# A vision-transformer tower: both images of a pair packed by one copy on 84 partitions, every shift hopped by DMA

**Trace summary.** How to read it: one execution, slowest core, us unless ns; L and a number is a source line. 1 busy time by engine, 2 the same in 40 slices (tenths; PEclk the granted TensorE clock), 3 DMA queues, 4 the chain that set the end, 5 groups by cost and what they waited for, 6 DMA issues and landing times.

```text
span 277.3 us, 5544 instructions; the slowest of 8 cores (272.6 to 277.3 us)
## 1 busy us (share of the span) xinstructions
PE 241.9 (87%) x2151; PEld 180.1 (65%) x2151; DVE 159.9 (58%) x408; ACT 129.3 (47%) x248; POOL 145.0 (52%) x131
## 2 busy tenths in 40 slices
PE   7859756988957895999799999699999989999995
PEld 6657436864843584687657776567687767767673
DVE  3143783454443376457556767439758786958063
ACT  2220211244143332458325583466548679587712
POOL 0331974963967829966618805974434420442421
PEclk9968967859986799599759999959999999999999
DMA  6839916049549376038200260013000100101011
GB/s 127 137 69 124 94 42 115 2 112 118 59 98 117 54 153 69 0 76 124 51 2 0 59 125 2 4 27 89 4 2 0 31 0 2 31 1 33 2 29 29
DMA packets 15896, 15.36 MB, mean 55 GB/s; under 512 B 1256, under 2 KB 14800, under 8 KB 15870
## 3 DMA queue, kind: packets, MB, share of 16 engines
q1 hardware_dynamic: 15332, 14.08, 30.9%
q10 hardware_dynamic: 538, 0.93, 1.7%
HBM read 8.62 MB, written 1.61 MB: 37 GB/s over the span
## 4 chain that ended last, share of the span: by engine, by line
PE 31%; POOL 28%; issue 18%; DMA 10%; DVE 5%; ACT 4%; SPq 3%; POOLq 0%; DVEq 0%; ACTq 0%
POOL x_stage L196 12%; POOL x_pack L196 8%; DMA pixels<-in_x 7%; PE bank L767 5%; PE bank L671 4%; DMA x_pack<-x_stage 4%; PE bank L785 3%; POOL rstd L284 3%; PE bank L769 2%; PE bank L702 2%; POOL x_tok L296 2%; POOL x_tok L293 2%; PE bank L818 2%; PE bank L739 2%; PE bank L836 2%
## 5 line engine op out<-in xcount | busy, mean ns | idle before, releaser
L532 DVE TENSOR_REDUCE row_max<-bank 100x2 fp32r<-100x394 f32 (+1 forms) x128 | 68.5, 561 | 37.5 <-PE bank L739 36.6
L394 ACT ACTIVATE probs<-bank 100x396 f32<-100x396 f32 (+1 forms) x128 | 59.7, 499 | 47.4 <-PE bank L769 46.6
L767 PE MATMUL bank<-q_hl,k_hi 32*100 32x198 f32 (+1 forms) x256 | 48.1, 304 | 3.6 <-POOL k_lo L319 2.3
L196 POOL COPY x_pack<-pixels 42x980 f32<-42x980 f32 x16 | 31.4, 1964 | 37.1 <-DMA pixels<-in_x 17.7
L671 PE MATMUL bank<-wtok_sb,x_pack 126*100 126x128 f32 (+1 forms) x320 | 44.0, 296 | 7.7 <-DMA x_pack<-x_stage 6.5
L284 POOL TENSOR_TENSOR rstd<-var,neg_half 100x4 f32<-100x4 f32 (+1 forms) x18 | 17.1, 949 | 59.3 <-DVE var L490 54.4
L671 PEld LDWEIGHTS bank<-wtok_sb,x_pack 126*100 126x100 f32 (+1 forms) x320 | 40.6, 184 | 10.8 <-issue 7.1
L196 POOL COPY x_stage<-pixels 42x980 f32<-42x980 f32 (+1 forms) x28 | 47.0, 1707 | 0.0
L739 PE MATMUL bank<-k_hi,q_hl 32*98 32x198 f32 (+1 forms) x256 | 42.5, 309 | 4.3 <-DVE row_max L532 2.1
L767 PEld LDWEIGHTS bank<-q_hl,k_hi 32*100 32x100 f32 (+1 forms) x256 | 32.2, 170 | 18.5 <-issue 8.9
L769 PE MATMUL bank<-q_max,k_lo 32*100 32x198 f32 (+1 forms) x256 | 41.9, 263 | 0.0
(11 more groups left out here) (64 smaller groups left out, 345.1 us busy)
## 6 DMA issues: line engine op xcount, KB each, us to landing
pixels<-in_x SPq DMA_DIRECT2D x48, 150.1 KB
x_pack<-x_stage SPq DMA_DIRECT2D x7, 324.0 KB
x_pack<-x_stage SPq DMA_DIRECT2D x7, 259.2 KB
out<-out_sb SPq DMA_DIRECT2D x7, 100.0 KB
out<-out_sb SPq DMA_DIRECT2D x7, 96.0 KB
x_pack<-x_stage SPq DMA_DIRECT2D x2, 160.8 KB
qkv_sb<-in_qkv_weights ACTq DMA_DIRECT2D x1, 320.0 KB, 12.0
wtok_sb<-in_wtok ACTq DMA_DIRECT2D x1, 315.0 KB
```

The source lines that it names most:

```text
L196: return copy(into, pixels[n % 2][:, m, :].rearrange("p (g q) -> p q g", q=PATCH)[:, s::SHIFTS, :])
L394: nc.scalar.activation(probs[m][0:KEYS[kt], kt, j, :], ST[u % 2][0:KEYS[kt], 0:G * W], ACT.Exp, scale=DK ** -0.5).then_inc(exp_ready, 1)
L532: nc.vector.reduce_max(row_max[m][0:rows, qt, 32 * j + DK:32 * j + DK + G], SA[u % 2][0:rows, 0:G * W].rearrange("p (g t) -> p g t", g=G)[ ...
L767: mm(ST[u % 2][0:rows, c], k_hi[n % NQ][r, m, g, t0:t0 + rows], q_hl[n % NQ][r, m, g, :], start=True, stop=False)
```

**Timings so far.**

| | before |
|---|---|
| time, median of 2 runs | 282.22 us (281.61 to 282.83) |
| time of the profiled execution | 279.12 us |
| its span, slowest core (core 4) | 277.3 us |
| TensorE (PE) busy | 241.9 us, 87% |
| VectorE (DVE) busy | 159.9 us, 58% |
| GpSimd (POOL) busy | 145.0 us, 52% |
| ScalarE (ACT) busy | 129.3 us, 47% |
| mean granted TensorE clock, 8 cores | 0.888 to 0.907 of full speed |
| DMA | 15.36 MB, mean 55 GB/s |

**Reference program.**

```python
# x: (128, 3, 196, 196); 14x14 patches of 14x14 pixels; 8 heads of 16; model width 128
patches = img.reshape(B, 3, 14, 14, 14, 14).transpose(0, 2, 4, 1, 3, 5).reshape(B, 196, 588)
h = concatenate([token, patches @ W.T + b], axis=1) + pos            # (B, 197, 128)
h = h + attention(layernorm(h)) @ out_w.T                             # softmax over 197 keys
h = h + ffn(layernorm(h))                     # tril(W1), exact gelu, tril(W2), with biases
```

**Change tried.** Both images of a pair now lie on one set of 84 partitions of `pixels` and `x_stage`, so that one copy packs a shift of both. For pair 0 the second image starts at partition 64, and its images are still packed one by one. All three shifts go to `x_stage` and are moved by DMA, one transfer for each shift and image. Pair 0 is packed by VectorE (shifts 0 and 1) and ScalarE (shift 2), and its hops are issued on ScalarE's queue. Pair 1 is packed by ScalarE, VectorE and GpSimd, one shift each. The weights are requested on SyncE's queue behind the pixels of pair 0, and pair 1's pixels right behind them. The epsilon of the layer norm is added from a tile. The orders of all engines are rewritten to fit; the fill matmuls of the start are 59 in place of 60 and placed anew, and a pair of them is added at the end.

```diff
-        pixels = [sb(f"pixels{p}", [ROWS, 2, GRID * IMG]) for p in range(2)]
-        x_stage = sb("x_stage", [ROWS, SHIFTS - 1, STEPS, GROUPS])
-        x_pack = [sb(f"x_pack{p}", [SHIFTS * ROWS, STEPS, GROUPS]) for p in range(2)]
+        pixels = [sb(f"pixels{p}", [HIGH + ROWS, GRID * IMG]) for p in range(2)]
+        x_stage = sb("x_stage", [HIGH + ROWS, SHIFTS, STEPS, W])
+        x_pack = [sb(f"x_pack{p}", [SHIFTS * ROWS, 2, STEPS, W]) for p in range(2)]
...
+        def rows_of(n, m):
+
+            first = (HIGH if n == 0 else ROWS) * (m or 0)
+            return slice(first, first + (2 * ROWS if m is None else ROWS))
+
+        def pack_part(copy, n, s, m=None):
+
+            r = rows_of(n, m)
+            return copy(x_stage[r, s, 0:steps(s), 1:SEQ],
+                        pixels[n % 2][r, :].rearrange("p (g q) -> p q g", q=PATCH)[:, s::SHIFTS, :])
+
+        def hop_part(queue, n, s, m):
+
+            return queue.dma_start(x_pack[n % 2][ROWS * s:ROWS * (s + 1), m, 0:steps(s), :],
+                                   x_stage[rows_of(n, m), s, 0:steps(s), :])
...
+            def hop(n, s):
+
+                if n == 1:
+                    sp.wait_ge(half_set, 1)
+                    sp.wait_ge(second_packed[s], 1)
+                else:
+                    sp.wait_ge(packed, SHIFTS * (n - 2) + s + 1)
+                upto(sp, tok_done, ln_count(n - 1))
+                for m in range(2):
+                    hop_part(sp, n, s, m).then_inc(hops_in[n % 2], 16)
...
-            load(0, 0); load(0, 1); hop_first(0); hop_first(1); load(1, 0); load(1, 1); load(2, 0); hop(1); load(2, 1)
-            hop(2); load(3, 0); load(3, 1); load(4, 0); hop(3); load(4, 1); load(5, 0); load_ffn(); hop(4); load(5, 1)
...
+            load(0, 0); load(0, 1); load_place(); load_embedding(); load_qkv(); load(1, 0); load(1, 1); load(2, 0)
+            hop(1, 0); hop(1, 1); hop(1, 2); load(2, 1); load(3, 0); load(3, 1); hop(2, 0); hop(2, 1); hop(2, 2)
...
+            def pack(n, s):
+
+                if s == 0:
+                    for m in range(2):
+                        pool.wait_ge(pixels_in[n % 2][m], 16 * C * (n // 2 + 1))
+                    pool.wait_ge(hops_in[(n - 1) % 2], 32 * SHIFTS * (n // 2))
+                pack_part(nc.gpsimd.tensor_copy, n, s).then_inc(packed, 1)
...
-            pack_first(0); pack_first(1); inverse_deviation(0, 0, 0); pack(1, 0); inverse_deviation(0, 0, 1)
-            pack(1, 1); low_part_of_k(0, 0, 0); low_part_of_k(0, 1, 0); low_part_of_k(0, 0, 1); pack(2, 0); pack(2, 1)
...
+            inverse_deviation(0, 0, 0); inverse_deviation(0, 0, 1); low_part_of_k(0, 0, 0); pack_second()
+            low_part_of_k(0, 1, 0); pack(2, 0); pack(2, 1); inverse_deviation(0, 1); normalise(0, 1)
...
-            act.dma_start(wtok_sb[:], wtok).then_inc(wtok_in, 16)
...
+            def hop_first(m):
+
+                act.wait_ge(half_set, 1)
+                for s in range(SHIFTS):
+                    act.wait_ge(first_packed[m][s], 1)
+                    hop_part(act, 0, s, m).then_inc(first_hop[m], 16)
...
+            pack_first(0); hop_first(0); pack_first(1); hop_first(1); keep_xhat(0, 0); q_high(0, 0, 0)
...
-                nc.vector.tensor_scalar(var[i][:, at], moments[i][:, at, 1], EPS, None, ALU.add)\
+                nc.vector.tensor_tensor(var[i][:, at], moments[i][:, at, 1], eps_sb[:, at], ALU.add)\
...
-            fill(40); embed(0, 0); embed(0, 1); fill(4); embed(0, 2); embed(0, 3); fill(3); turn_xhat(0, 0, 0)
...
+            fill(44); embed(0, 0); embed(0, 1); fill(4); embed(0, 2); embed(0, 3); turn_xhat(0, 0, 0); fill(2)
```

More of the change, by code:

```diff
@@ L22 @@
 STEPS = -(-PATCH // SHIFTS)
-GROUPS = 2 * SEQ + 1
+HIGH = 64
 LAST = PATCH - SHIFTS * (STEPS - 1)
@@ L117, in vit_kernel @@
         pixels_in = [[sem(f"pixels_in{p}{m}") for m in range(2)] for p in range(2)]
-        first_packed = [sem(f"first_packed{m}") for m in range(2)]
+        first_packed = [[sem(f"first_packed{m}{s}") for s in range(SHIFTS)] for m in range(2)]
         first_hop = [sem(f"first_hop{m}") for m in range(2)]
+        second_packed = [sem(f"second_packed{s}") for s in range(SHIFTS)]
         packed = sem("packed")
@@ L185, in ln_bank, with steps @@
             return FFN if n == 0 and m == 1 else LN
[L187 to L196, removed]
+        def steps(s):
+            return STEPS if s < LAST else STEPS - 1
+        def rows_of(n, m):
[8 more added lines that the diff above has]
+                                   x_stage[rows_of(n, m), s, 0:steps(s), :])
         def ffn_bank(m):
@@ L209, in load, with load_embedding, load_place, load_qkv @@
                 if n == 2:
-                    sp.wait_ge(first_packed[m], SHIFTS)
-                elif n > 2:
-                    sp.wait_ge(packed, 2 * (n - 3) + m + 1)
+                    for s in range(SHIFTS):
+                        sp.wait_ge(first_packed[m][s], 1)
+                elif n == 3:
+                    for s in range(SHIFTS):
+                        sp.wait_ge(second_packed[s], 1)
+                elif n > 3:
+                    sp.wait_ge(packed, SHIFTS * (n - 3))
                 for c in range(C):
+                    at = rows_of(n, m).start + PATCH * c
                     sp.dma_start(
-                        pixels[n % 2][PATCH * c:PATCH * (c + 1), m, :].rearrange("p (i w) -> p i w", w=IMG),
+                        pixels[n % 2][at:at + PATCH, :].rearrange("p (i w) -> p i w", w=IMG),
                         x[2 * n + m, c, :, :].rearrange("(i p) w -> p i w", p=PATCH)).then_inc(arrived, 16)
+            def load_embedding():
+                sp.dma_start(wtok_sb[:], wtok).then_inc(wtok_in, 16)
+                sp.dma_start(token_sb[:], token_consts).then_inc(tokens_in, 16)
+            def load_place():
+                sp.dma_start(place_sb[:], place_consts).then_inc(place_in, 16)
+            def load_qkv():
+                sp.dma_start(qkv_sb[:], qkv_weights).then_inc(qkv_in, 16)
             def load_ffn():
@@ L261, in _, with pack_second @@
         def _(pool):
[L262 to L278, removed]
+            def pack(n, s):
[4 more added lines that the diff above has]
+                pack_part(nc.gpsimd.tensor_copy, n, s).then_inc(packed, 1)
+            def pack_second():
+                for m in range(2):
+                    pool.wait_ge(pixels_in[1][m], 16 * C)
+                    pool.wait_ge(first_hop[m], 16 * SHIFTS)
+                pack_part(nc.gpsimd.tensor_copy, 1, 2).then_inc(second_packed[2], 1)
             def inverse_deviation(i, n, m=None):
@@ L320, in low_part_of_k @@
                                         ALU.mult, ALU.add).then_inc(k_lo_ready, 1)
[L323 to L326, removed]
+            for g in (0, SEQ):
                 nc.gpsimd.memset(x_stage[:, :, :, g:g + 1], 0.0)
@@ new lines, in _ @@
+            low_part_of_k(3, 1); pack(5, 2); inverse_deviation(0, 4); normalise(0, 4); inverse_deviation(1, 1)
+            normalise(1, 1); low_part_of_k(4, 0); pack(6, 0); add_b2(1); low_part_of_k(4, 1); pack(6, 1)
+            inverse_deviation(0, 5); pack(6, 2); normalise(0, 5); pack(7, 0); low_part_of_k(5, 0); pack(7, 1)
+            inverse_deviation(1, 2); normalise(1, 2); add_b2(2); pack(7, 2); inverse_deviation(0, 6); normalise(0, 6)
+            low_part_of_k(5, 1); add_b2(3); inverse_deviation(1, 3); normalise(1, 3); inverse_deviation(0, 7)
@@ L346, in _ @@
+            normalise(0, 7); inverse_deviation(1, 4); normalise(1, 4); low_part_of_k(6, 0); low_part_of_k(6, 1)
+            add_b2(4); low_part_of_k(7, 0); inverse_deviation(1, 5); normalise(1, 5); low_part_of_k(7, 1); add_b2(5)
+            add_b2(6); inverse_deviation(1, 6); normalise(1, 6); add_b2(7, 0); inverse_deviation(1, 7, 0)
+            inverse_deviation(1, 7, 1); add_b2(7, 1)
         @block.scalar
@@ L417, in pack_first @@
                 act.wait_ge(pixels_in[0][m], 16 * C)
-                pack_part(nc.scalar.copy, 0, m, 2).then_inc(first_packed[m], 1)
-            act.dma_start(wtok_sb[:], wtok).then_inc(wtok_in, 16)
-            act.dma_start(token_sb[:], token_consts).then_inc(tokens_in, 16)
-            act.dma_start(place_sb[:], place_consts).then_inc(place_in, 16)
-            act.dma_start(qkv_sb[:], qkv_weights).then_inc(qkv_in, 16)
+                pack_part(nc.scalar.copy, 0, 2, m).then_inc(first_packed[m][2], 1)
@@ new lines, in pack_second @@
+            def pack_second():
+                for m in range(2):
+                    act.wait_ge(pixels_in[1][m], 16 * C)
+                    act.wait_ge(first_hop[m], 16 * SHIFTS)
+                pack_part(nc.scalar.copy, 1, 0).then_inc(second_packed[0], 1)
+            def hop_first(m):
+                act.wait_ge(half_set, 1)
+                for s in range(SHIFTS):
+                    act.wait_ge(first_packed[m][s], 1)
+                    hop_part(act, 0, s, m).then_inc(first_hop[m], 16)
@@ new lines, in _ @@
```

(103 more changed lines are left out.)

231 lines of the change are left out of this document (70 added, 161 removed).

**Outcome.** Faster: a run takes 11.6% less time than it did.

| | before | after |
|---|---|---|
| time, median | 280.5 us (278.72 to 283.65, 10 runs) | 248.69 us (245.44 to 250.16, 11 runs) |
| ratio to before, 95% interval | | 0.8836 [0.8787, 0.8884] |
| span of the profiled run, slowest core | 277.3 us | 247.0 us |
| TensorE busy | 241.9 us (87%) | 226.6 us (92%) |
| TensorE's idle time (span less busy) | 35.4 us | 20.4 us |

What follows compares the result with a forecast made beforehand. From 20 to 100 us the kernel was taken as not held by TensorE's own work, its chain running through GpSimd's packing copies, pixel loads and hops. 3 + 4 + 8 + 3 - 2 = 16 us gave 266 us, range 255 to 277.

Steps and rivals of the forecast that it cites:

- 84 partitions cost what 42 did: GpSimd's packing: free size stays with both images on 84 partitions, so three copies, about 5.4 us per pair, replace six taking 10.7.
- 8 us for the shorter copies of pairs 2 to 4: Halved copies take 16 us from GpSimd there; 8 counted, since GpSimd also waits for VectorE.
- 3 for pairs 5 to 7: Past 110 us, where the chain passes mostly to TensorE, pairs 5 to 7 give 3 us more.
- the start, 3 us: Pair 0's pixels no longer share the start with the weights; its first matmul comes about 3 us earlier.
- pair 1, 4 us: Pixels requested right behind the weights, packing split: data ready over 10 us earlier, 4 counted, as pair 0's attention stands before.
- the larger hops: Every pair hops 907 KB in place of 583, some 2 to 3 us of transfer, mostly hidden; 2 us taken off.
- The way to the other side: Longer hops hold back pixel loads, pair 0's copies on VectorE and ScalarE delay its softmax; 284 us; slower had chance 0.10.

**Why the prediction came out at half the gain: the copies were priced low, the orders not at all.**

**The main cause.** Two things made the kernel about 32 us faster (ratio 0.8836). The first is shorter packing on GpSimd: with half of the copies of pairs 2 to 7 left out and nothing else touched, the old kernel took 266.8 us in place of 281.7, 15 us less. The second is the new order of the engines' work: with the new packing but all orders as before the kernel took 266.4 us, 18 us more than the finished one. The same from the other end: with the copies of pairs 2 to 7 made twice in the finished kernel, so that GpSimd had their old work back, it took 268.9 us, about 21 us more than the finished one and still 12 us less than the kernel before (ratio 0.9571). Together they give more than one by one: the ratios 0.9474 (fewer copies alone) and 0.9571 (all but the shorter copies) have the product 0.907, against 0.8836.

When the embedding of a pair was ready (the start of VectorE's addition to it, us, medians of the eight cores; for the doubled copies core 3, by 11 us the slowest, is left out):

| | pair 1 | pair 4 | pair 7 |
|---|---|---|---|
| kernel before | 52.7 | 128.0 | 205.2 |
| before, half of the copies of pairs 2 to 7 left out | 52.3 | 116.0 | 192.0 |
| new packing, all orders as before | 50.2 | 115.3 | 190.3 |
| kernel after | 49.1 | 104.8 | 174.5 |
| after, copies of pairs 2 to 7 made twice | 48.9 | 113.1 | 192.8 |

**Right: GpSimd's packing held the kernel, and 84 partitions cost what 42 did.** A copy of 42 x 980 took a median of 1.87 us, one of 84 x 980 took 1.84 to 2.05, most of them near 1.87, and GpSimd's packing went from 78.4 us to 33.3. (The 1.71 us that I gave to a copy of 980 elements is the mean of a group of which half are copies of 784; the sum of six is not touched by it.) The Trainium skill, "GPSIMD Engine Reference", section "Architecture", says that each of the engine's eight cores works on its own 16 partitions, so that more partitions are other cores' work at the same time; the trace agrees.

**Wrong: the size of that term.** I counted 8 us for the shorter copies of pairs 2 to 4 and 3 for pairs 5 to 7, 11 in all, because GpSimd also waits for VectorE and TensorE bounds the later part. The copies alone gave 15 us in the old orders, and cost 21 in the new ones. The table says where: in the old orders they bring pair 4's embedding 12 us earlier and pair 7's 13, so it was the 8 us that was too low; in the new orders they are worth 8 us at pair 4 and 18 at pair 7, so there it was the 3 us. The discount looked at GpSimd's own idle time; but the copies also delay the normalised tokens behind them, for which TensorE waited 9.3 us before, 4.2 with half of the copies left out, not at all after, and 6.4 to 10.8 with doubled copies. How much of the 15 to 21 us goes by this wait was not taken apart.

**Missing: the granted clock.** The span fell by 30.3 us, of which TensorE's idle time gave 15.0 (35.4 to 20.4) and its busy time 15.3 (241.9 to 226.6), for the same matmuls but one. The mean clock rose from 0.895 to 0.944 on the profiled cores, and busy time times clock stayed nearly the same (217 and 214 us). With half of the copies left out in the old kernel the split is the same, 7.2 us of idle time and 6.9 of busy time. The gaps come first: in the kernel before TensorE was busy for only 0.89 us between 107 and 110 us, at a clock of 1.00, and from 113 to 116 us the clock was 0.50 with TensorE busy all the time. From 60 to 180 us the stretches of 40 us had 0.83, 0.86 and 0.93 of 2.4 GHz before and 1.00 after; from 140 to 180 us, where TensorE was already 92% busy before, it started 375 matmuls before and 446 after. My sum priced waits and had no term for the matmuls around them, which run faster once the waits are gone; that gave about as much again as the waits. The Trainium skill, "TensorE: Matmul & The Clock Gate", section "Part 1: The HAM clock gate (the 'warmup' mystery)", says that the throttled state is the default and that activity releases it; the windows agree, as the clock came back from 0.50 at 113 us to 1.00 by 119 us with TensorE busy throughout. No run kept the gaps and held up the clock by filler, so this split is read from the traces and not tried by itself.

**Missing: the orders.** The sum had no term for them, though every engine's order was rewritten, which I took as fitting the new packing. With the new packing but the old orders the kernel took 266.4 us, 18 us above the finished one, with GpSimd just as lightly loaded (100.5 us). There TensorE still waited 8.0 us for GpSimd, 5.0 of it for the low part of k and 3.0 for normalised tokens; in the finished kernel it does not wait for GpSimd at all. By the table the orders are worth 10 us at pair 4 and 16 at pair 7. Which engine's order it is was not taken apart.

**Wrong: the start, 3 us, and pair 1, 4 us.** The first embedding started at 20.1 to 22.7 us on the eight cores and not earlier than the 16.5 to 18.5 of before: pair 0's hops shared the DMA engines with the weights and pair 1's pixels and took 11.5 us on the chain. With pair 1's pixels requested only after the hops it started at 17.1 to 17.9 us, which is still not earlier than before. The Trainium skill, "DMA: Bandwidth & Descriptors", section "Queues, rings and completion order", says that each DMA engine takes turns between the queues that have work for it; the hops had ScalarE's queue and still lost 4.8 us on the profiled core, which agrees. The early request of pair 1's pixels, for which I counted 4 us, bought nothing: pair 1's packing stands behind pair 0's hops and behind pair 0's first q and k, and began at 32.7 us, where it had begun at 28.0 before; and pair 1's embedding was ready at 47.4 us with the request held back and at 49.1 with it. It was 3.6 us earlier than before all the same (52.7), but with the old orders a lead of 2.1 us over the old kernel with half of its copies left out did not show in the time (0.9476 and 0.9474). The kernel with the held loads took 247.5 us against 248.7, and by 60 us the kernels before and after had started 240 and 244 matmuls. Of the 7 us of these two terms the runs show nothing, to within about 4 us.

**Not measured apart: the larger hops.** I took off 2 us for 907 KB per pair in place of 583. All of the new data path beside the shorter copies (these hops, the early pixels, the freed wait) came to zero in the old orders, to within about 4 us: 0.9476 with it, 0.9474 with the halved copies alone. Making GpSimd wait again for the embedding before it packs left the finished kernel at 249.1 us.

**The way to the other side** that was feared, longer hops holding back the pixels, did not come about: DMA moved 18.04 MB in place of 15.36 in a shorter time, and GpSimd's wait for pixels was 16.5 us in place of 17.7.

**What to carry to other kernels.**

When an engine off the busiest one's path serves it through an in-order queue, count what stands behind the long operation, not the engine's idle time: 30 us of copies on an engine busy for half of the span were worth 15 to 21 us. Where the clock is below full behind gaps, price a removed wait twice, once as the wait and once as the clock it gives back (here the two were about equal), and do not call a stretch bound by TensorE because it is 92% busy at 0.93. A change that shortens one engine's work and rewrites the orders is two changes; here they were worth about the same.

**What the runs showed that was not expected.**

- With the new packing in the old orders, one mixed order of loads, hops and a store on SyncE's in-order queue cost 7 us (273.8 against 266.4 us): the queue waited 10.7 us for the store's output while GpSimd, and behind it TensorE (11.4 us), waited for the hop behind it.
- A delay of 4.8 us of the first useful matmul moved the end by no more than noise (248.7 and 247.5 us); about 1.5 us of it was left at the last pair's embedding.
- With all 8 cores at work and TensorE busy for 39.9 of 40 us on the profiled core, the granted clock was still 1.00. Near the end, behind a stretch in which TensorE was busy for 1.33 of 2 us, it fell to 0.50 for some 8 us in which TensorE was never idle.
